# A delta-rule attention and ternary FFN layer on eight cores: another order of steps from the Z projections on, and 30 unused products between them

### What does this kernel compute?

```python
# x: (4, 256, 256)
h = layernorm(x)
q, k, v, z = split((h @ W_qkvz).reshape(b, s, 16, 512), [128, 256, 384])
b_gate, a = split((h @ W_ba).reshape(b, s, 16, 2))
q, k, v = silu(causal_depthwise_conv4(q, k, v))
beta = sigmoid(b_gate)
g = -exp(A_log) * softplus(a + dt_bias)
# gated delta rule: q, k of unit length, gc = cumsum(g) in a chunk
Tm = where(strict_lower, -(k * beta) @ k.T * decay, 0)
inv = inverse(eye - Tm)                       # unit lower triangular
u = inv @ (v * beta)
w = inv @ (k * beta * exp(gc))
v_new = u - w @ S
out = (q * exp(gc)) @ S + (lower(q @ k.T) * decay) @ v_new
S = S * exp(g_last) + (k * exp(g_last - gc)).T @ v_new
core = norm_weight * rmsnorm(out) * silu(z)
x = x + layernorm(core @ W_out)
# FFN with ternary weights: scale = mean|W|, W_q = clip(round(W / scale), -1, 1) * scale
h = layernorm(x)
x = x + layernorm((silu(h @ Wup_q.T) * (h @ Wgate_q.T)) @ Wdown_q.T)
```

### Which lines change?

The lists of four engines are changed from about the Z projections on: no step is taken away, and the same steps stand in another order. The TensorE list has four new steps `warm.n`, which issue n products of 128x256 into a free PSUM bank whose result nothing reads: `warm.2` ahead of the first MY, `warm.12` ahead of the level-0 LM of groups 2 and 3, `warm.12` ahead of the level-1 MY of groups 0 and 1, and `warm.4` ahead of the level-1 LM of group 2. `idle_bank` now takes the one of banks 0, 1, 2 that was used longest ago and waits until it has been read; `busy`, which issues the products, is unchanged.

```diff
--- before.py
+++ after.py
@@ -34,39 +34,30 @@
 
 
 ORDERS = {
-    "tensor": """
-        ba proj.K.0 gc proj.K.1 proj.K.2 at.0 at.1 gcb.0 gcb.1 at.2 proj.K.3 at.3 gcb.2 proj.K.4 gcb.3 proj.K.5
-        proj.K.6 proj.K.7 kT.0 proj.Q.0 kU.0 gram.0.0 gram.0.1 kT.1 kU.1 proj.Q.1 gram.1.0 gram.1.1 kU.2 kT.2
-        gram.2.0 gram.2.1 kT.3 proj.Q.2 kU.3 gram.3.0 proj.Q.3 gram.3.1 proj.Q.4 eg.0 eg.1 eg.2 proj.Q.5
-        proj.Q.6 proj.Q.7 proj.V.0 proj.V.1 proj.V.2 proj.V.3 qT.0 proj.V.4 proj.V.5 proj.V.6 proj.V.7 qT.1
-        proj.Z.0 proj.Z.1 proj.Z.2 proj.Z.3 LM.0.0 LM.0.1 MY.0.0 MY.0.1 kq.0 vT.0.0 qT.2 vT.0.1 kq.1 LM.1.0
-        LM.1.1 LM.0.2 LM.0.3 MY.1.0 MY.1.1 MY.0.2 MY.0.3 kq.2 vT.1.0 LM.1.2 LM.1.3 vT.1.1 MY.1.2 vT.2.0 ye.0
-        vT.2.1 ye.1 MY.1.3 qT.3 kq.3 total st.0 st.1 kS.0 ye.2 eg.3 kS.1 vT.3.0 vT.3.1 yo.0 yo.1 o.0 o.1 ye.3
-        st.2 st.3 kS.2 kS.3 oT.0 oT.1 yo.2 yo.3 o.2 o.3 out.0 oT.2 out.1 oT.3 out.2 out.3""",
+    "tensor": """ba proj.K.0 gc proj.K.1 proj.K.2 at.0 at.1 gcb.0 gcb.1 at.2 proj.K.3 at.3 gcb.2 proj.K.4 gcb.3 proj.K.5 proj.K.6 proj.K.7 kT.0 proj.Q.0 kU.0 gram.0.0 gram.0.1 kT.1 kU.1 proj.Q.1 gram.1.0 gram.1.1 kU.2 kT.2 gram.2.0 gram.2.1 kT.3 proj.Q.2 kU.3 gram.3.0 proj.Q.3 gram.3.1 proj.Q.4 eg.0 eg.1 eg.2 proj.Q.5 proj.Q.6 proj.Q.7 proj.V.0 proj.V.1 proj.V.2 proj.V.3 qT.0 proj.V.4 proj.V.5 proj.V.6 proj.V.7 qT.1 proj.Z.0 proj.Z.1 proj.Z.2 proj.Z.3 LM.0.0 LM.0.1 warm.2 MY.0.0 MY.0.1 kq.0 kq.1 vT.0.0 vT.0.1 qT.2 LM.1.0 LM.1.1 warm.12 LM.0.2 LM.0.3 warm.12 MY.1.0 MY.1.1 MY.0.2 MY.0.3 kq.2 vT.1.0 warm.4 LM.1.2 vT.1.1 LM.1.3 vT.2.0 vT.2.1 ye.0 MY.1.2 ye.1 MY.1.3 kq.3 qT.3 total st.0 st.1 ye.2 kS.0 kS.1 eg.3 vT.3.0 vT.3.1 yo.0 yo.1 o.0 o.1 ye.3 st.2 st.3 kS.2 oT.0 kS.3 oT.1 yo.2 yo.3 o.2 o.3 out.0 oT.2 out.1 oT.3 out.2 out.3""",
     "scalar": """
         xnT gates proj.K.0 proj.K.1 proj.K.2 at.0 at.1 gcb.0 at.2 proj.K.3 at.3 gcb.1 gcb.2 proj.K.4 gcb.3
         silu_set silu.K.0 proj.K.5 proj.K.6 silu.K.1 silu.K.2 proj.K.7 silu.K.3 silu.K.4 proj.Q.0 kT.0 kC.0 kU.0
         kU.1 proj.Q.1 kT.1 silu.K.5 kC.1 silu.K.6 silu.K.7 kT.2 kU.2 kC.2 kT.3 kU.3 kC.3 proj.Q.2 proj.Q.3
         proj.Q.4 pack.3.0 xp exp_set eg.0 proj.Q.5 proj.Q.6 proj.Q.7 proj.V.0 proj.V.1 kroot.0 silu_set silu.Q.0
-        silu.Q.1 tap.2.0 proj.V.2 proj.V.3 silu.Q.2 tap.2.1 tap.2.2 tap.2.3 silu.Q.3 proj.V.4 proj.V.5 exp_set
-        eg.1 eg.2 egl kroot.1 qT.0 proj.V.6 proj.V.7 tap.2.4 tap.2.5 tap.2.6 silu_set z.0 tap.2.7 z.1 z.2 z.3
-        silu.Q.4 place.3 place.2 LM.0.0 LM.0.1 qT.1 silu.Q.5 silu.Q.6 MY.0.0 silu.V.0 silu.Q.7 silu.V.1 MY.0.1
-        wsum.0 vT.0.0 vT.0.1 qT.2 LM.1.0 LM.1.1 silu.V.2 LM.0.2 LM.0.3 wsum.1 silu.V.3 MY.0.2 MY.1.0 MY.0.3
-        MY.1.1 LM.1.2 silu.V.4 LM.1.3 silu.V.5 vT.1.0 vT.1.1 vT.2.0 MY.1.2 wsum.2 vT.2.1 MY.1.3 st.0 silu.V.6
-        qT.3 st.1 silu.V.7 exp_set eg.3 yo.0 yo.1 vT.3.0 vT.3.1 o.0 o.1 fac.0 st.2 fac.1 st.3 oT.0 oT.1 yo.2
-        yo.3 o.2 fac.2 o.3 fac.3 oT.2 oT.3""",
+        silu.Q.1 tap.2.0 proj.V.2 proj.V.3 silu.Q.2 tap.2.1 silu.Q.3 proj.V.4 exp_set kroot.1 proj.V.5 eg.1 eg.2
+        egl qT.0 proj.V.6 proj.V.7 silu_set tap.2.2 z.0 tap.2.3 tap.2.4 tap.2.5 tap.2.6 z.1 z.2 z.3 tap.2.7
+        place.3 place.2 LM.0.0 LM.0.1 silu.Q.4 silu.Q.5 silu.Q.6 qT.1 MY.0.0 silu.V.0 MY.0.1 silu.V.1 wsum.0
+        vT.0.0 vT.0.1 LM.1.0 LM.1.1 qT.2 silu.Q.7 LM.0.2 LM.0.3 wsum.1 silu.V.2 silu.V.3 MY.1.0 MY.1.1 MY.0.2
+        MY.0.3 silu.V.4 silu.V.5 vT.1.0 LM.1.2 LM.1.3 vT.1.1 vT.2.0 vT.2.1 wsum.2 MY.1.2 MY.1.3 st.0 st.1
+        silu.V.6 qT.3 silu.V.7 exp_set vT.3.0 yo.0 eg.3 yo.1 vT.3.1 o.0 o.1 fac.0 st.2 fac.1 st.3 oT.0 yo.2 yo.3
+        oT.1 o.2 fac.2 o.3 fac.3 oT.2 oT.3""",
     "vector": """
         xnT gate_ins gates gc proj.K.0 proj.K.1 proj.K.2 proj.K.3 proj.K.4 proj.K.5 proj.K.6 proj.K.7 knorm.0
         gram.0.0 gram.0.1 knorm.1 gram.1.0 gram.1.1 knorm.2 gram.2.0 gram.2.1 knorm.3 gram.3.0 gram.3.1 pack.3.1
-        pack.3.3 blocks sub.0.31 flip.1 flip.0 proj.V.0 proj.V.1 proj.V.2 YX.0.0 kq.0 kq.1 YX.0.1 proj.V.3
-        proj.V.4 proj.V.5 kq.2 YX.0.2 YX.0.3 proj.V.6 proj.V.7 ye.0 ye.1 kq.3 total kS.0 kS.1 ye.2
-        below.0 digits.0 fac.0 ye.3 fac.1 o.0 o.1 kS.2 kS.3 below.1 digits.1 fac.2 o.2 fac.3 o.3
-        below.2 digits.2""",
+        pack.3.3 blocks sub.0.31 flip.1 flip.0 proj.V.0 proj.V.1 kq.0 YX.0.0 proj.V.2 YX.0.1 kq.1 proj.V.3
+        proj.V.4 proj.V.5 YX.0.2 YX.0.3 kq.2 proj.V.6 proj.V.7 ye.0 ye.1 total kq.3 kS.0 kS.1 ye.2 below.0
+        digits.0 fac.0 ye.3 fac.1 o.0 o.1 kS.2 kS.3 below.1 digits.1 fac.2 o.2 fac.3 o.3 below.2 digits.2""",
     "gpsimd": """
-        clear fours rows.0 rows.1 rows.2 rows.3 preset masks.0 masks.1 masks.2 masks.3 consts proj.Q.0
-        proj.Q.1 pack.0.0 pack.0.1 pack.0.2 pack.0.3 pack.1.0 pack.1.1 pack.1.2 pack.1.3 pack.2.0 pack.2.1
-        pack.2.2 pack.2.3 pack.3.2 proj.Q.2 proj.Q.3 proj.Q.4 proj.Q.5 proj.Q.6 kroot.0 proj.Q.7 place.0 kp.0
-        lift.0 lift.1 kp.1 kp.2 kroot.1 place.1 kp.3""",
+        clear fours rows.0 rows.1 rows.2 rows.3 preset masks.0 masks.1 masks.2 masks.3 consts proj.Q.0 proj.Q.1
+        pack.0.0 pack.0.1 pack.0.2 pack.0.3 pack.1.0 pack.1.1 pack.1.2 pack.1.3 pack.2.0 pack.2.1 pack.2.2
+        pack.2.3 pack.3.2 proj.Q.2 proj.Q.3 proj.Q.4 proj.Q.5 proj.Q.6 proj.Q.7 lift.0 lift.1 place.0 kroot.0
+        kroot.1 kp.0 kp.1 kp.2 place.1 kp.3""",
     "sync": """
         small load.K.0 load.K.1 load.K.2 load.K.3 load.Q.0 wo.0 load.Q.1 load.Q.2 wo.1 load.Q.3 load.V.0
         load.V.1 load.V.2 load.V.3 load.Z.0 load.Z.1 load.Z.2 load.Z.3 ffn.0 ffn.1 ffn.2 wo.2 wo.3""",
@@ -694,10 +685,10 @@
 
             def idle_bank(at):
 
-                if at < PE_STEPS.index(("proj", *PROJ[-1])):
-                    return bank(WORK[sum(1 for step in PE_STEPS[:at] if step in WORK)])
-                projected(max(t for t in range(len(PROJ)) if t % N_PROJ_BANKS == WARM_BANK - PROJ_BANK))
-                return work[WARM_BANK]
+                last = {BANK[i]: i for i, step in enumerate(WORK) if step in PE_STEPS[:at]}
+                b = min((0, 1, 2), key=lambda b: last[b])
+                read_out(pe, WORK[last[b]])
+                return work[b]
 
             def busy(n, ps):
 
```

### What did one profiled run look like?

How to read it: one execution, slowest core, us unless ns; L and a number is a source line. 1 busy time by engine, 2 the same in 40 slices (tenths; PEclk the granted TensorE clock), 3 DMA queues, 4 the chain that set the end, 5 groups by cost and what they waited for, 6 DMA issues and landing times.

```text
span 150.6 us, 3341 instructions; the slowest of 8 cores (149.0 to 150.6 us)
## 1 busy us (share of the span) xinstructions
PE 135.1 (90%) x1092; PEld 118.7 (79%) x1092; DVE 121.7 (81%) x364; ACT 115.0 (76%) x346; POOL 73.4 (49%) x124
## 2 busy tenths in 40 slices
PE   7899999798999999999559978799999999998990
PEld 7778786597998888843259978599999999887970
DVE  0537998899699999999999799996478795787653
ACT  3134799999986569999999999999869755514671
POOL 7742999459988999999950840900030000000000
PEclk9999999999999999999986999959999999999998
DMA  5880660743004754440009960000044000000000
GB/s 117 261 273 14 205 220 9 274 139 101 38 4 139 192 202 156 139 152 3 0 13 305 250 276 0 4 0 0 2 144 141 0 4 0 0 0 0 4 0 35
DMA packets 3888, 14.38 MB, mean 95 GB/s; under 512 B 416, under 2 KB 928, under 8 KB 3488
## 3 DMA queue, kind: packets, MB, share of 16 engines
q1 hardware_dynamic: 3872, 14.17, 30.0%
HBM read 14.04 MB, written 0.13 MB: 94 GB/s over the span
## 4 chain that ended last, share of the span: by engine, by line
PE 50%; ACT 33%; DVE 9%; issue 4%; DMA 3%; ACTq 0%; DVEq 0%
PE work L633 10%; PE pair L633 8%; PE proj L599 8%; DVE chan_k L358 5%; PE proj L817 5%; ACT chan_v L899 4%; PE proj L633 4%; PE work L651 3%; DMA x_sb<-in_x 3%; ACT L1038 3%; PE work L846 2%; ACT chan_k L899 2%; ACT raw_v L911 2%; PE work L712 2%; ACT L1040 2%
## 5 line engine op out<-in xcount | busy, mean ns | idle before, releaser
L599 PE MATMUL proj<-yo,w_raw 128*128 128x256 f32 (+1 forms) x192 | 37.8, 348 | 1.5 <-DVE chan_k L358 1.4
L599 PEld LDWEIGHTS proj<-yo,w_raw 128*128 128x128 f32 x192 | 31.4, 190 | 6.1 <-DVE chan_k L358 2.4
L358 DVE SCALAR_TENSOR_TENSOR chan_v<-raw_v,small,chan_v 128x255 f32<-128x255 f32 (+2 forms) x48 | 23.0, 550 | 0.1
L358 DVE SCALAR_TENSOR_TENSOR chan_k<-proj,small,chan_k 128x255 f32<-128x255 f32 (+2 forms) x48 | 19.0, 471 | 1.2 <-ACT chan_k L899 1.1
L453 POOL TENSOR_TENSOR chan_q<-chan_q,shifted 128x256 f32<-128x256 f32 x24 | 17.6, 734 | 1.9
L476 POOL TENSOR_TENSOR chan_q<-chan_q,eg 128x512 f32<-128x512 f32 x4 | 5.9, 1474 | 24.8 <-PE pair L651 13.5
L448 POOL TENSOR_TENSOR shifted<-raw_q,small 128x256 f32<-128x256 f32 x24 | 14.9, 623 | 0.0
L1162 DVE TENSOR_TENSOR pair<-prod,pair 128x110 f32<-128x110 f32 (+30 forms) x56 | 12.2, 259 | 0.2
L1157 DVE TENSOR_TENSOR prod<-lb,pair 128x110 f32<-128x110 f32 (+30 forms) x56 | 11.9, 248 | 0.3
L899 ACT ACTIVATE chan_k<-proj,small 128x256 f32<-128x256 f32 x16 | 6.6, 474 | 3.6 <-PE proj L599 3.6
L599 PE MATMUL proj<-w_raw,yo 128*128 128x512 f32 x16 | 7.6, 605 | 1.3 <-ACT zs L1049 1.1
(11 more groups left out here) (282 smaller groups left out, 381.6 us busy)
## 6 DMA issues: line engine op xcount, KB each, us to landing
w_raw<-in_w_pieces SPq DMA_DIRECT2D x16, 512.0 KB, 3.9
ffn_raw<-in_w_ffn SPq DMA_DIRECT2D x3, 1024.0 KB, 10.5
w_o<-in_w_out SPq DMA_DIRECT2D x4, 512.0 KB, 4.8
x_sb<-in_x SPq DMA_DIRECT2D x1, 256.0 KB, 3.9
small<-in_small SPq DMA_DIRECT2D x1, 144.5 KB, 3.8
out<-x_sb SPq DMA_DIRECT2D x1, 128.0 KB, 1.7
```

The costliest lines, as they stand in the source:

```text
L358: engine.scalar_tensor_tensor(out=acc, in0=src, scalar=w_conv[:, s, h, TAPS - 1 - back:TAPS - back], in1=acc, op0=ALU.mult, op1=ALU.add).t ...
L599: ins = pe.matmul(ps, a, b, start=(i == 0), stop=(i == len(terms) - 1))
```

### What were the times without the change?

| | |
|---|---|
| time, median of 3 runs | 152.27 us (151.99 to 154.26) |
| the profiled execution: its time, its span | 152.33 us, 150.6 us (cores 149.0 to 150.6) |
| TensorE products, busy | 135.1 us (90%), 1092 instructions |
| VectorE busy | 121.7 us (81%) |
| ScalarE busy | 115.0 us (76%) |
| GpSimd busy | 73.4 us (49%) |
| chain that ended last | PE 50%, ACT 33%, DVE 9%, issue 4%, DMA 3% |
| mean granted TensorE clock of the cores | 0.961 to 0.983 |

### Faster or slower?

The kernel now needs 0.6% more time.

The changed kernel takes 153.32 us (median of 11 runs, lowest 152.53) where the kernel before takes 152.38 us beside it: a ratio of 1.006, with a 95% interval of 1.0042 to 1.0077. It is slower by about 0.9 us, where 0.8 us less was forecast, and it lies just above the upper end of the stated range (153.2 us). The profiled execution took 153.32 us; its slowest core has a span of 151.6 us, 1.0 us more than before.

What follows compares the result with a forecast made beforehand. From 74 to about 105 us it saw no engine idle for long. Products (about 1.9 us lost) and clock (1.7 us back) nearly cancel; order plus a little clock gives 0.8 us: 151.5 us, range 149.8 to 153.2.

Steps and rivals of the forecast that it cites:

- The price of the products: TensorE, 74 to about 105 us: 30 added products take 3.9 us at full clock, some 2 us of them in waits.
- about 1.9 us: The part of the products' 3.9 us outside TensorE's waits before 98 us, said to delay joins and transposes.
- The clock: TensorE, 96 to 104 us: the products keep it loaded, which should remove the low clock and give back 1.7 us.
- The order: Reordered lists: ScalarE's copy of Y about 1 us sooner, VectorE waiting 2 us for kq.0; 0.8 us gained in all.
- the copy of Y: ScalarE, level-0 MY join: the copy it waited 1.51 us for should come about 1 us sooner.
- half of the first gain: About half of the gain from Y's copy coming about 1 us sooner counted as kept; 0.8 us with a little from the clock.
- The way to the other side that was named: TensorE stays at low clock, products cost 0.26 us each, VectorE's wait passes on to ye and st: 154.2 us.

### Why was the prediction wrong?

**The main cause.** The changed kernel is slower (153.32 us against 152.38, ratio 1.006) because two things hold up the level-0 LM joins of groups 2 and 3, for whose results ScalarE, the engine that is nearly always busy in this stage, has to wait. In what follows, "kq.1 read early" is a change of one word in VectorE's list: it reads kq.1 ahead of its third turn of taps of V and no longer behind it. The first is the 12 unused products ahead of them, 1.6 us of TensorE: with kq.1 read early, taking away these 12 alone brought the time from 152.37 to 151.34 us, a ratio of 1.0029 to one of 0.9965. The second is that the LM of group 3 takes the PSUM bank of kq.1, which VectorE reads only behind the third turn of V: reading kq.1 ahead of that turn brought the ratio from 1.006 to 1.0029 with the products (intervals that overlap a little, so this one is weaker) and from 1.0087 to 1.0026 without them (intervals clear of each other). With both gone the new order with 18 products is faster than the kernel before, by 0.35%. ScalarE's waits for the two joins are 0.63 and 0.93 us on the slowest core of the changed kernel, and neither is on any core with both gone. How they reach the end: `total`, the step ahead of the state chain, waits 0.4 us for ScalarE's third sum of the FFN weights, and the chain starts 1.07 us later than before (105.92 against 104.85 us), the whole loss of the span.

**The price of the products: the step that failed.** The prediction took 30 products at 0.13 us each, 3.9 us, which was their length (12 took 1.6 us), and set them against TensorE's waits and its clock only. It took 2 us to fall into waits and let the rest, "about 1.9 us", cancel with the clock. But products are not spread over the waits of a stage; each group stands ahead of one step. The first 12 stood where TensorE had no wait: on the slowest core of the kernel before it was busy for 4.00 of 4 us from 84 to 88 us.

```profile
84.00:88.00 4.00, 4.00 (x101) 3.81 (x100) 2.93 (x6) 4.00 (x13) 3.68 (x6) 1.00 0.97 313
```

So all of their 1.6 us went into the two LM. Part of that had room: on this core the joins were done at 88.40 us and ScalarE came to copy them at 89.74 us. What follows them on ScalarE came later by what was left and ScalarE could not fill with other work. The critical chain of the kernel before (the work that ended last, followed back) stood on ScalarE from 84 to 98 us; that was the engine to count on. Three pieces of it (start us, us, what):

```profile
90.94 2.00 ACT ffn_low L1103 x2
97.68 0.53 ACT chan_v L1044
98.25 1.03 PE pair L651 x4
```

**The clock: right, but worth less than the sum said.** The prediction expected the low clock at 96 to 104 us to go, and it did: the granted clock there went from 0.80 and 0.78 to 1.00 on the slowest core, and was 1.00 on all eight cores in 85 to 106 us. It counted 1.7 us for it. In the new order with kq.1 read early, 18 products against none brought 0.61%, 0.9 us; there the low clock had stood at 96 to 106 us on five cores, the slow ones, and `total` did not wait for ScalarE on them. In the order before, with the clock at 1.00 in this stage on all cores, the 30 products left the kernel 1.06% slower. The traces point to the last wait ahead of the state chain: in the changed kernel the step `total` waits 0.4 us for ScalarE's third sum on every core, so TensorE's clock no longer sets that start by itself.

**The order: a gain was counted and a loss was there.** The prediction had the copy of Y after the first join come about 1 us sooner; it came 0.51 us sooner on the slowest core (76.86 against 77.37 us), and most of that was gone when kq.0 started (81.66 against 81.79 us), as the MY join behind the copy took 3.62 us and not 3.24, at a lower granted clock. It had VectorE wait 2 us for kq.0, and it waited 1.56. That this came out near is luck: the 12 taps ahead of it ended at 82.1 us and not at 79.9, since they took 8.24 us and not 6.2, and kq.0 was read at 83.67 us, as late as before (83.70). The prediction followed that wait only along VectorE, to its last taps of V, and let "half of the first gain" stand. What it did not look at is who waits for VectorE's reads: PSUM banks are handed from step to step, in the order of the TensorE list, so moving kq.1 ahead of vT.0.0 gave its bank to the next join. The new order without any product measured 153.54 us, a ratio of 1.0087, with 2.0 us of TensorE waiting for VectorE's read of kq.1, and the clock falling in that wait (a mean of 0.69 or 0.70 in 85 to 96 us on all cores).

**The way to the other side that was named.** The prediction named as its strongest opponent a way to 154.2 us: the low clock stays, the products cost double, and VectorE's wait passes on to the state chain. The time did go up, by less, and by another way: the clock was full from 85 to 106 us, and TensorE's work stood in front of a result that ScalarE needed.

**Two parts that are not a sum.** The order alone costs 0.87%, the products alone 1.06%, both together 0.60% and not 1.9%. The products fill the wait that the order makes: with the 12 ahead of the LM, TensorE reaches the bank of kq.1 only 0.35 us before it is free, not 2.0 us before, and it does not fall to the lower clock. A forecast that adds the two parts would have missed as well.

**What stays open.** With VectorE's list of before in the changed kernel it took 156.57 us, a ratio of 1.0287. Six cores waited about 2 us for the bank of kq.0 ahead of the first 12 products and two did not; the six are slower by 1.5 us and more. The trace shows what goes with it: on the six GpSimd began its products of Q with the decay at 81.5 to 82.5 us, beside VectorE's last taps, and the 18 taps took 12.6 to 12.7 us; on the two it began at 83.2 and 83.6 us, and they took 10.6 us. No run moved GpSimd's work alone, so this stays a reading of the trace, and the price of GpSimd's part of the new order is not known. ScalarE's list was not varied either. In the new one the last evictions of V's transposes for group 2 (vT.2.1, 1.24 us) stand ahead of the third sum, for which `total` waits, and before they stood behind it; what that costs no run shows.

### What carries over to other kernels?

Ask of every filler product which step stands behind it and who waits for that step. Here 18 products at three other places (12 of them right behind the LM of groups 2 and 3) brought 0.6%, with the clock held up, and 12 ahead of that LM took the same 0.6% away. When steps of a TensorE list change places, write down which PSUM bank each gets and who empties it: the price of a late read shows up at a step that has no data from it. And a list in which one engine reads two results late may be mended by one moved word; it should be looked for before the whole order is judged.

### What did the runs show of the hardware?

VectorE's taps (two inputs in SBUF, 128x255) took much longer in the stretch in which GpSimd was busy. In the new order GpSimd is busy from 74 to 82 us with copies (`lift`, `place`) and small products that it did later before. The taps of that stretch, by duration (ns min/median/max), in the changed kernel and in the kernel before:

```profile
L349 DVE SCALAR_TENSOR_TENSOR chan_v<-raw_v,small,chan_v x12: 469/822/1251, 73.9 to 81.6; 128x255 f32<-128x255 f32 x4, 128x254 f32<-128x254 f32 x4, 128x253 f32<-128x253 f32 x4
```

```profile
L358 DVE SCALAR_TENSOR_TENSOR chan_v<-raw_v,small,chan_v x18: 465/470/1248, 73.7 to 82.6; 128x255 f32<-128x255 f32 x6, 128x254 f32<-128x254 f32 x6, 128x253 f32<-128x253 f32 x6
```

12 taps now take 8.24 us, 0.69 us each, where 18 took 9.34 us, 0.52 us each. In the changed kernel this is hidden, since VectorE waits 1.56 us for kq.0 behind them anyway. With VectorE's list of before it is not hidden: 18 taps took 12.74 us there on the slowest core, and 10.6 us on the two cores on which GpSimd's products of Q began behind most of them. The Trainium skill, page "SBUF — State Buffer", section "Who interferes with whom", says that a VectorE instruction with two SBUF inputs contends with a GpSimd instruction that reads SBUF. The medians of 822 against 470 ns agree with it; no run here took GpSimd's part alone.
